# Second attention: two joined matmul runs per step, three value buffers, and a reordered VectorE step

### What does this kernel compute?

```python
DILATIONS = np.array([1, 1, 2, 2, 4, 4, 8, 8])
q = einsum('bld,hed->bhle', query, Wq) + bq
k = einsum('bld,hed->bhle', key, Wk) + bk
v = einsum('bld,hed->bhle', value, Wv) + bv
idx = arange(Lq)[None, :, None] + offsets[None, None, :] * dil[:, None, None]
scores = einsum('bhld,bhlkd->bhlk', q, k_win)
attn = softmax(where(valid, scores, -1e9))
out = einsum('bhlk,bhlkd->bhld', attn, v_win)
return out @ Wc.T + bc
...
x = x + attention0(layernorm(x), ctx)
x = x + experts0(layernorm(x))
x = x + attention1(layernorm(x), ctx)     # the part that changes
x = x + experts1(layernorm(x))
```

### What was edited?

The heads of dilation 2 are computed with tiles 32 wide instead of 64, and TensorE's order becomes one run of whole-width work and one of 32-wide tiles per step. The turn and the output come two sequences behind the scores rather than one, the values have three buffers, and the later stages of the tail move back by a step. VectorE's weights now stand behind the scores and the expert rows of the step. ScalarE takes over half of the key bias addition, GpSimd the attention bias. The core of the diff:

```diff
-        vw = area(0, 2048).rearrange("p (z c) -> p z c", z=2)
+        vw = area(0, 1024 * RING_V).rearrange("p (z c) -> p z c", z=RING_V)
...
         def turned_at(ph, b):
+            if ph == "d":
+                return keep[:, LQ:2 * LQ]
...
-        TURN_C, TAIL_D, LOGITS_D = 2, 3, 4
+        TURN_C, TURN_D, NORM_D, TAIL_D, LOGITS_D = 2, 2, 3, 4, 5
...
                         return
                     if ph == "d":
                         reused(act, s["keep"], b)
-                    reused(act, s["lg"], b)
+                        if b:
+                            act.wait_ge(s["lg"], b)
+                        act.wait_ge(tails["c"]["tp"], min(NB, PART0.seqs + b + TAIL_D - 1 - TURN_C))
+                    else:
...
 
             def d_vw_copy(b, z):
                 act.wait_ge(d_vwp, b + 1)
-                reused(act, d_y, b)
-                nc.scalar.copy(vw[:, z], psum[:, 4:6, :].rearrange("p a c -> p (a c)")).then_inc(d_vw, 1)
+                if b >= RING_V:
+                    act.wait_ge(d_y, b - RING_V + 1)
...
-            software_pipeline(act, [(0, d_vw_copy), (1, d_aT_copy), (TAIL_D, tail_evict("d")), (0, d_ctail), (0, d_softmax),
-                                    (7, lambda b, z: e_early(b + 7))], peel=NB)
+            def d_keys(p, half):
+                act.wait_ge(d_kps, 2 * p + half + 1)
+                if p >= 2:
+                    act.wait_ge(d_s, 2 * p - 2)
+                for h in range(4 * half + 2, 4 * half + 4):
+                    k = nc.scalar.activation(keys[:, p % 2, h].rearrange("p b s -> p (b s)"), psum[:, 1, 2 * P * (h % 2):2 * P * (h % 2 + 1)],
+                                             ACT.Identity, bias=uvec[:, h:h + 1])
+                k.then_inc(d_keys_act, 1)
+
+            def d_next_keys(b, z):
+                if b // 2 + 1 < NB // 2:
+                    d_keys(b // 2 + 1, b % 2)
+
+            for half in range(2):
+                d_keys(0, half)
+            software_pipeline(act, [(1, d_vw_copy), (2, d_aT_copy), (TAIL_D, tail_evict("d")), (0, d_ctail), (1, d_softmax),
+                                    (0, d_next_keys), (7, lambda b, z: e_early(b + 7))], peel=NB)
...
             def c_gather(at, h):
                 if at in range(PARTS[h].seqs):
+                    if h and at >= TURN_D + 1:
+                        pool.wait_ge(d_y, at - TURN_D)
...
+            def d_add_bias(b, z):
+                if b == 0:
+                    pool.wait_ge(l1_dve, L1_DONE)
+                pool.wait_ge(tails["c"]["xn"], b + 1)
+                nc.gpsimd.tensor_tensor(x[:, b, :], x[:, b, :], bias_rows[:, 0, :], ALU.add).then_inc(d_xb, 1)
...
-            software_pipeline(pool, [(0, lambda b, z: c_gather(b, 1)), (0, lambda b, z: c_tail(b, 1)),
-                                     (1, tail_rstd("d")), (TAIL_D, tail_keep("d")), (0, e_biases),
+            software_pipeline(pool, [(0, lambda b, z: c_gather(b, 1)), (NORM_D, tail_rstd("d")), (TAIL_D, tail_keep("d")),
+                                     (0, lambda b, z: c_tail(b, 1)), (0, d_add_bias), (0, e_biases),
                                      (7, lambda b, z: gate_exp(0) if b + 7 == NB - 2 else None)], peel=NB)
...
                 dve.wait_ge(d_kps, 2 * p + half + 1)
                 if p >= 2:
                     dve.wait_ge(d_s, 2 * p - 2)
-                of = slice(4 * half, 4 * half + 4)
+                of = slice(4 * half, 4 * half + 2)
                 nc.vector.tensor_tensor(keys[:, p % 2, of].rearrange("p h b s -> p h (b s)"),
-                                        psum[:, 0:2, :].rearrange("p a (h c) -> p (a h) c", h=2),
-                                        uvec[:, of].unsqueeze(2).to_broadcast([P, 4, 2 * P]), ALU.add).then_inc(d_keys_set, 1)
+                                        psum[:, 0, :].rearrange("p (h c) -> p h c", h=2),
...
-            software_pipeline(dve, [(1, d_weights), (0, lambda b, z: e_route(b)), (0, d_scores), (2, tail_norm("d")),
-                                    (0, lambda b, z: c_tail(lambda late: d_step(b, late), 1)), (0, d_next_keys),
-                                    (0, add_bias(1, d_xb)), (1, d_residual), (1, tail_stats("d", d_x)), (1, tail_aggr("d")),
-                                    (7, lambda b, z: e_early(b + 7))], peel=NB)
+            software_pipeline(dve, [(0, lambda b, z: e_route(b)), (1, d_scores), (NORM_D, d_residual), (NORM_D, tail_stats("d", d_x)),
+                                    (NORM_D, tail_aggr("d")), (0, d_combine), (0, d_next_keys),
+                                    (0, d_cnorm), (1, d_weights), (NORM_D, tail_norm("d")), (7, lambda b, z: e_early(b + 7))], peel=NB)
...
                     if ph == "d":
-                        pe.wait_ge(d_x, min(b + TAIL_D - 1, NB))
+                        pe.wait_ge(tails["c"]["ev"], min(NB, PART0.seqs + b + TAIL_D - 2 - TURN_C))
+                        if b == ROUTED + 1:
+                            pe.wait_ge(r_dve, 1)
                     turn(turned_at(ph, b), xrow[:, b, :] if ph == "b" else of["xn"][:, z, :], P).then_inc(s["tp"], 1)
...
                 if 2 * p + half:
-                    pe.wait_ge(d_keys_set, 2 * p + half)
+                    pe.wait_ge(d_keys_dve, 2 * p + half)
+                    pe.wait_ge(d_keys_act, 2 * p + half)
...
-            def d_values(b):
+            def d_values_whole(b, z):
                 if b:
                     pe.wait_ge(d_vw, b)
                 nc.tensor.matmul(psum[:, 4, 0:2 * D], ctxS[:, b, :], vo1[:, 0:2, :].rearrange("p h d -> p (h d)"), start=True, stop=True)
+
+            def d_values_tiles(b, z):
                 for e in range(2):
-                    for i in range(2):
-                        nc.tensor.matmul(psum[half_rows(i), 4, (2 + e) * D:(3 + e) * D], ctxS[:, b, half_rows(e)], vo1[:, 2 + i, :],
+                    for i in range(4):
+                        slots = class_rows(2 * e + i % 2)
+                        nc.tensor.matmul(psum[class_rows(i), 4, (2 + e) * D:(3 + e) * D], ctxS[:, b, slots], vo1[:, 2 + i // 2, :],
                                          start=True, stop=True)
...
                                              start=True, stop=True)
                 m.then_inc(d_vwp, 1)
...
-            def d_next_values(b, z):
-                if b + 1 < NB:
-                    d_values(b + 1)
-
-            def d_scores(b, z):
+            def d_scores_whole(b, z):
                 pe.wait_ge(tails["c"]["ev"], b + 1)
-                pe.wait_ge(d_keys_set, 2 * (b // 2) + 2)
+                pe.wait_ge(d_keys_dve, 2 * (b // 2) + 2)
+                pe.wait_ge(d_keys_act, 2 * (b // 2) + 2)
                 if b >= 2:
                     pe.wait_ge(d_aT, b - 1)
+                nc.tensor.matmul(psum[:, 2 + z, 0:2 * P], xT[:, b, :], keys[:, b // 2 % 2, 0:2, z], start=True, stop=True)
+
+            def d_scores_tiles(b, z):
                 of = keys[:, b // 2 % 2, :, z]
-                nc.tensor.matmul(psum[:, 2 + z, 0:2 * P], xT[:, b, :], of[:, 0:2], start=True, stop=True)
-                for e in range(2):
-                    nc.tensor.matmul(psum[half_rows(e), 2 + z, 2 * P:3 * P], xT[:, b, half_rows(e)], of[:, 2:4, half_rows(e)],
-                                     start=True, stop=True)
-                for c in range(CLASSES):
-                    m = nc.tensor.matmul(psum[class_rows(c), 2 + z, 3 * P:4 * P], xT[:, b, class_rows(c)], of[:, 4:8, class_rows(c)],
-                                         start=True, stop=True)
+                for at, heads, slots in ((2 * P, slice(2, 4), lambda c: half_rows(c // 2)), (3 * P, slice(4, 8), class_rows)):
+                    for c in range(CLASSES):
+                        m = nc.tensor.matmul(psum[class_rows(c), 2 + z, at:at + P], xT[:, b, class_rows(c)], of[:, heads, slots(c)],
+                                             start=True, stop=True)
                 m.then_inc(d_s, 1)
...
-            def d_output(b, z):
+            d_sum = psum[:, BANK_TAIL, 128:128 + D]
+
+            def d_output_whole(b, z):
                 pe.wait_ge(d_aT, b + 1)
                 pe.wait_ge(d_vw, b + 1)
                 if b:
                     pe.wait_ge(d_x, b)
-                if b >= TAIL_D - 1:
-                    pe.wait_ge(tails["d"]["ev"], b - TAIL_D + 2)
-                dst = psum[:, BANK_TAIL, 128:128 + D]
                 for h in range(2):
-                    nc.tensor.matmul(dst, a1T[:, z, h * P:(h + 1) * P], vw[:, z, h * D:(h + 1) * D], start=(h == 0), stop=False)
-                for e in range(2):
-                    nc.tensor.matmul(dst[half_rows(e)], a1T[:, z, 2 * P:3 * P][:, half_rows(e)], vw[:, z, (2 + e) * D:(3 + e) * D],
-                                     start=False, stop=False)
-                for c in range(CLASSES):
-                    m = nc.tensor.matmul(dst[class_rows(c)], a1T[:, z, 3 * P:4 * P][:, class_rows(c)],
-                                         vw[:, z, (4 + c) * D:(5 + c) * D], start=False, stop=True)
```

(62 more changed lines are left out.)

### Where does the old version spend its time?

One profiled execution on the slowest core, in us unless ns is written; L12 is line 12 of the kernel. 1 busy time (PEld: TensorE's weight loads), 2 busy tenths in 40 slices (PEclk: granted clock), 3 DMA queues, 4 the chain that ended last, 5 costly groups with the idle time before them and its releaser, 6 DMA issues.

```text
span 459.3 us, 12230 instructions
## 1 busy us (share of the span) xinstructions
PE 385.5 (84%) x3946; PEld 285.9 (62%) x3946; DVE 315.3 (69%) x1118; ACT 283.7 (62%) x920; POOL 190.5 (41%) x342
## 2 busy tenths in 40 slices
PE   1787666639799979966999999899999999968985
PEld 0433323227676756655999989667777776646875
DVE  3599999985458895853644675369787877764742
ACT  1499999995656654513787778266566666654330
POOL 1654555451024442881774671314646343232100
PEclk9988999967989997966999999999999999995999
DMA  5899998000100000111443442100000000000011
GB/s 110 127 298 280 272 288 222 5 0 2 36 6 5 6 3 7 34 40 50 132 134 95 121 116 70 36 1 25 14 26 20 8 1 2 2 2 0 9 38 47
DMA packets 60512, 30.88 MB, mean 67 GB/s; under 512 B 16034, under 2 KB 58020, under 8 KB 60452
## 3 DMA queue, kind: packets, MB, share of 16 engines
q1 hardware_dynamic: 55668, 24.85, 20.8%
q0 software_dynamic: 2048, 4.20, 3.0%
q10 hardware_dynamic: 2736, 1.07, 1.1%
HBM read 14.37 MB, written 15.73 MB: 66 GB/s over the span
## 4 chain that ended last, share of the span: by engine, by line
PE 36%; DVE 4%; issue 4%; DMA 4%; POOL 2%; ACT 2%; SPq 1%; POOLq 0%; DVEq 0%; ACTq 0%
PE psum L1809 6%; PE psum L1842 6%; PE psum L1592 4%; PE psum L1820 3%; PE psum L1860 3%; PE psum L1874 2%; PE psum L1853 2%; PE psum L1856 2%; PE psum L1898 2%; SPq L578 1%; PE psum L1916 1%; ACT work L827 1%; PE psum L1900 1%; DMA c_area<-by_expert,rows_at 1%; PE psum L1903 1%
## 5 line engine op out<-in xcount | busy, mean ns | idle before, releaser
L714 ACT ACTIVATE wa<-psum,negmax 128x120 f32<-128x120 f32 x256 | 68.0, 431 | 0.9 <-DVE negmax L1111 0.9
L1809 PE MATMUL psum<-c_area,work 128*128 128x128 f32 x368 | 50.2, 280 | 0.0
L1627 PE MATMUL psum<-wa 64*128 64x480 f32 x128 | 38.3, 680 | 11.8 <-issue 8.8
L746 ACT ACTIVATE work<-psum 120x1024 f32<-120x1024 f32 x32 | 31.0, 1021 | 26.6 <-PE psum L1750 26.6
L827 ACT ACTIVATE work<-work,d 128x32 f32<-128x32 f32 (+2 forms) x128 | 42.7, 334 | 6.3 <-DVE d L1512 6.1
L1124 DVE BATCH_NORM_STATS2 scored<-wa 128x6 f32<-128x240 f32 x128 | 43.3, 402 | 3.6 <-issue 2.8
L1809 PEld LDWEIGHTS psum<-c_area,work 128*128 128x128 f32 x368 | 45.6, 195 | 0.0
L909 POOL TENSOR_TENSOR wa<-kT,cst 128x960 f32<-128x960 f32 x16 | 28.6, 1789 | 37.4 <-ACT kT L695 37.4
L1029 POOL DMA_INDIRECT c_area<-by_expert,rows_at x32 | 31.2, 976 | 25.9 <-DMA by_expert<-c_area 18.3
L1458 DVE TENSOR_TENSOR c_area<-psum,c_area 128x256 f32<-128x256 f32 x46 | 19.5, 424 | 29.5 <-ACT c_area L802 24.1
L980 POOL DMA_INDIRECT by_expert<-scored,rows_at x32 | 31.8, 994 | 18.8 <-PE psum L1592 10.9
(11 more groups left out here) (263 smaller groups left out, 963.4 us busy)
## 6 DMA issues: line engine op xcount, KB each, us to landing
by_expert<-work SPq DMA_DIRECT2D x12, 768.0 KB, 6.5
c_area<-by_expert SPq DMA_DIRECT2D x46, 64.0 KB, 1.8
by_expert<-c_area SPq DMA_DIRECT2D x46, 64.0 KB
x<-in_x_dram ACTq DMA_DIRECT2D x16, 64.0 KB, 3.7
work<-in_L_ffn_w_down_dram SPq DMA_DIRECT2D x1, 1024.0 KB
wa<-mscratch SPq DMA_DIRECT2D x64, 2.0 KB
out_dram<-wa SPq DMA_DIRECT2D x32, 32.0 KB, 1.6
wa<-in_ctx_dram SPq DMA_DIRECT2D x16, 60.0 KB, 3.7
```

Of the source, the lines that this page charges most:

```text
L714: e = nc.scalar.activation(prob[:, z, head, :], psum[:, score_bank(b, half) + h // 4, (h % 4) * LK:(h % 4 + 1) * LK], ACT.Exp, bias=negmax ...
L746: nc.scalar.activation(probT[:, z, half * HALF0:(half + 1) * HALF0, :].rearrange("p h q -> p (h q)"), psum[0:LK, 2 * half:2 * half + 2, :] ...
L1627: m = nc.tensor.matmul(psum[:, score_bank(b, half) + g, 0:4 * LK], qs[rows, z, :], kexp[rows, z, 4 * half:4 * half + 4].rearrange("p i k - ...
L1809: m = nc.tensor.matmul(psum[:, n % 2, j * P:(j + 1) * P], ct_w[:, n % 2, j * P:(j + 1) * P], ct_xT[:, n % 2, :], start=True, stop=True)
```

### How fast was the old version?

| what | before |
| --- | --- |
| time, median of 3 runs | 464.08 us (460.2 to 464.33) |
| the profiled execution: time, span | 461.13 us, 459.3 us |
| busy over the span: TensorE | 385.5 us (84%) |
| VectorE, ScalarE, GpSimd | 315.3 us (69%), 283.7 us (62%), 190.5 us (41%) |
| share of TensorE in the chain that ended last | 36% |
| softmax exponentials (L827) on ScalarE | 128, 42.7 us in all |
| key bias addition (L1498) on VectorE | 16, 1213 ns each |
| value eviction (L821) on ScalarE | 16, 1011 ns each |

### What was expected?

TensorE was taken to bound the second attention. About 0.8 us over 15 steps, 12 us, less about 1.5 us of drain, gave 10.5 to 12 us off 464.1: 453 us, range 445 to 460.

### What happened to the run time?

Change in run time: -3.3%.

The kernel takes 448.31 us (median of 10 runs, 446.57 to 452.01) against 464.21 us before (10 runs, 460.2 to 466.66). The ratio is 0.967, 95% interval 0.964 to 0.971: 3.3% faster.

A forecast was written before the change was run, and what follows sets the result against it.

The forecast's parts named there:

- TensorE bounds the second attention: Second attention: TensorE busy for all 30 us at full clock, VectorE with 24.1 and ScalarE 19.1 us of work.
- Changes of shape cost a surplus of 0.35 us: TensorE's step: values, scores and output each pay 0.35 us, 1.05 in all; about 0.2 stays, gaining 0.85 us.
- The other engines must follow: Second attention, per step: ScalarE rises from 4.8 to about 5.5 us, VectorE falls from 6.0 to about 5.2.
- scores, softmax, weights and norm form a loop: Second attention: in-order waits tie the engines in a loop of about 6.3 us, close under the new 6.6 us step.
- The fear that VectorE's new order would make a step of 7.6 us: Second attention: softmax waiting behind this step's scores lets the loop set the step; 468 us, slower by over 1%: 0.08.
- One more step of lag costs 1.5 us in the drain: End of the second attention's pipeline: one more step of lag takes about 1.5 us off the gain.
- A time of 453 us, 445 to 460: Whole kernel: 10.5 to 12 us off 464.1, giving 453 us; faster by over 1% at 0.82.

### Why was the prediction right, and where its sizes were off?

The main cause of the outcome is the number of times a step in which TensorE changes the shape of its tiles. It fell from nine to two, each change holds TensorE for about 0.16 us on average, and the step went from 7.46 to 6.34 us. Two runs show the two halves of the change: with the half-width heads as 32-wide tiles alone, in the old order, the kernel took 455.8 us; with the runs of the new kernel taken apart again it took 454.2 us, not 448.3. Both had six changes and a step of 7.01 us. With a third shape put back as one run (three changes) the step was 6.50 us.

*TensorE bounds the second attention.* Right. Moving 2.6 us of VectorE's work in 30 us to other engines, without touching TensorE, left the time at 463.0 us and the step at 7.46.

*Changes of shape cost a surplus of 0.35 us for each of values, scores and output, 1.05 us a step, of which 0.2 us remains.* The mechanism was right, the sum a quarter too small. The surplus was measured against key matmuls at 1.89 us for eight, but 1.89 us is the length of a group with the end of its last matmul; from its start to the next group's it holds TensorE for 1.73 us, 0.216 each. Counted by starts, with 0.108 us for 128 columns, the surplus of the value runs is 0.20 + 0.15 + 0.16 = 0.51 us, that of the scores 0.49 and that of the output 0.39: 1.4 us a step, of which the two changes left keep 0.3. A step saved 1.12 us, not 0.85. Lengths of pipelined matmuls must be taken from start to start.

The Trainium skill, "TensorEngine Tiling (Array Packing)", section "Key Properties", says that a change of the tiling mode, as against the tile, drains TensorE. The traces agree in direction: groups of one shape follow each other at the rate of streaming, and each change of shape costs 0.15 to 0.17 us on average; that it is a drain which takes this time no run here shows.

*The other engines must follow; scores, softmax, weights and norm form a loop close under the new step.* Half right. The step came out at TensorE's 6.34 us, with ScalarE at 5.5 us of work a step as forecast and VectorE at 5.4 instead of 5.2. The loop has some room in a plain step, for with 0.8 us of work a step put back on VectorE (0.5 of the key bias, 0.28 of the attention bias), busy 28.5 of 30 us, the step was still 6.34. It is near, though: two steps took 6.5 and 6.7 us when VectorE's weighting was slowed by GpSimd. The fear that VectorE's new order would make a step of 7.6 us did not come true: the turn (the transposition of the weights on TensorE) comes a step later too, and in a plain step the weights are done at 350.7 us while TensorE turns them at 351.3.

*One more step of lag costs 1.5 us in the drain.* Wrong. From the last scores to the first gate matmul the kernel took 12.7 us, 1.4 less than before; TensorE waited 3.6 us at one place there before, and now at most 2.1 us at one place. At the other end, from the first key product to the first scores, it took 0.9 us more, and there it was the new order that cost: a third group of key products stands before the first scores. No run changed the lag alone, so its own price stays open.

*A time of 453 us, 445 to 460.* The measured 448.3 us is in the range, and the gain 15.9 us where 11 were forecast. A mis-sized step (0.27 us more on each of 15 steps) and a drain that cost nothing make up more than that difference. Against them stands what the forecast did not have: in the last two steps TensorE waits while VectorE picks the experts of the first half, 2.7 us at once, the granted clock then falls to 0.52 for 3.3 us, which cost 1.6 us, and nearly all of the 2.2 us that these steps could give is lost. With the joined runs taken apart the same two steps took 13.2 us instead of 15.6, though the drain behind them took 1.7 us more. That the forecast of the time was off by less than 5 us is in part luck: the step's gain was too small, and these losses were left out.

### What carries over to other kernels?

On a busy TensorE, count how often consecutive matmuls change the tile shape, and compare start to start how long a group takes before the same shape and before another one. Where heads or blocks of several widths alternate, order the work of a step by shape, across operations if need be, and compute the rarer width with the smaller tile if the streaming stays equal; to find enough independent work of one shape, let operations run on different sequences of the pipeline. Work moved off an engine that is not the bottleneck gave nothing here in the full steps, and what it is moved to may get in the way. Look at the last steps by themselves: there an order that is best in the full steps can leave the bounding engine waiting.

### What did the runs show of the hardware?

A change of tile shape on TensorE, between output widths of 128, 64 and 32, cost 0.15 to 0.17 us at full clock on average over a step, and TensorE counts as busy meanwhile: a busy share of 100% hid 1.4 us of 7.46. In the kernel before, a single change away from 64 or 32 cost 0.14 to 0.16 us. A change away from 128 cost 0.20 us where the whole-width group stood alone between narrower ones, and 0.10 where it followed other whole-width work.

After TensorE had waited for 2.70 us, the granted clock was 0.52, nearly all at 1.2 GHz, for 3.3 us of the kernel after. With the moved work put back on VectorE a wait of 2.69 us at the same place left it at 1.00. So this loss did not come with every execution.

GpSimd's elementwise work slowed VectorE. In the kernel after, VectorE's three weighting instructions and GpSimd's bias addition and building of `b2t` (bias rows of the second experts) lie on top of each other. The kernel after, timeline, VectorE, GpSimd and the weight load of TensorE that waits for them:

```profile
349.64 1.09 DVE L1555 TENSOR_TENSOR work<-work,d 128x256 f32<-128x256 f32 x3
...
350.00 0.59 POOL L1074 TENSOR_TENSOR x<-x,small 128x128 f32<-128x128 f32 x1
...
355.98 1.76 DVE L1555 TENSOR_TENSOR work<-work,d 128x256 f32<-128x256 f32 x3
...
356.17 1.22 POOL L1040 TENSOR_TENSOR b2t<-b2h,own 128x512 fp32r<-128x512 f32 x1
...
357.79 0.42 PEld L1625 LDWEIGHTS psum<-cst,work 128*128 128x128 f32 x4 [0.38 <-DVE work L1555]
```

In the kernel before, the same three instructions took 0.83 us; beside the bias addition they take 1.09, and beside both 1.76, after which the weight load on TensorE waits 0.38 us for them. With the bias addition back on VectorE they took 0.83 us again in the steps without `b2t`, and 1.44 us beside it. In the old order, with the same addition on GpSimd but at another time than these instructions, they took 0.83 us too. So moving the attention bias to GpSimd relieved VectorE of a 0.28 us addition and cost it 0.26 us of slowing in a plain step. The Trainium skill, "GPSIMD Engine Reference", section "1. Specifications", says that GpSimd shares its SBUF interfaces with VectorE and contends with VectorE instructions of two SBUF inputs. These are such instructions, and the trace agrees.
